# Mixture-of-experts weights of a fused four-layer kernel: a ring of five slots of two chunks in place of four

## The chip, the cores and the metric

One Trainium2 chip, all 8 cores. The batch of 16 is split over the cores, two batch entries on each, and every core runs the same program on its own entries with a copy of all the weights. The time is the device time of the slowest core in microseconds (us). The kernel before takes 618.8 us, the median of three runs (617.79 to 619.77).

## The reference, cut to what matters

Eight residual steps are computed in a row, each an attention against a context of 1444 tokens or a feed-forward layer. Three of the feed-forward layers are mixtures of experts. For the first of them:

```python
router_logits = jnp.einsum('bsh,he->bse', hidden_states, Wr)
topk_logits, selected = jax.lax.top_k(router_logits, TOP_K)
router_probs = jax.nn.softmax(topk_logits, axis=-1)
for e in range(NUM_EXPERTS):
    w_e = jnp.where(selected == e, router_probs, 0.0).sum(axis=-1, keepdims=True)
    g = jnp.clip(jax.nn.silu(jnp.einsum('bsh,hi->bsi', hidden_states, Wg[e])), -7.0, 7.0)
    u = jnp.einsum('bsh,hi->bsi', hidden_states, Wu[e])
    out = out + jnp.einsum('bsi,ih->bsh', g * u, Wd[e]) * w_e
```

The second has the same shapes (8 experts of 256 columns); the third has 32 experts of 96 columns, top 8. The layers in their order are: attention with 32 heads, mixture 0, wide attention, mixture 1, grouped attention, mixture 2, wide attention with projections and cached keys, and a quantised layer.

## The kernel before

Each layer is a stage with one function per engine. The stages are named a0 (32 heads), m0, w1, m1, g2, m2 (the three mixtures are m0, m1 and m2), p3 and w3 (last attention) and q3. Every engine runs the stages one after the other in program order, and semaphores tie the engines together. A core holds 200 tokens (two entries of 100), so every expert is computed for all 200 tokens and weighted by the router.

A mixture walks over chunks of 128 inner columns: 16 chunks in m0, 16 in m1 and 24 in m2, 56 in all. For a chunk TensorE runs eight matmuls for gate and up (`project`, line 1070), ScalarE a tanh (line 1109), VectorE two products (lines 1189 and 1196), GpSimd the product with the router's weight (line 1139), and TensorE, three chunks later, four matmuls back (`fold`, line 1077). In m2 every second chunk has four transposes more, which spread the router's weights (line 1059). `d_done` counts the folded chunks.

The weights of two chunks (a group) come in one DMA of 768 KB, 6144 bytes to a partition. `ExpertWeights` (line 961) holds a ring of `SLOTS` groups in SBUF, and the 28 groups of all three mixtures run through it in one sequence. SyncE (SP) issues every DMA of the kernel on one queue. In a0's `prefetch` (line 945) it issues the first `SLOTS` groups, behind the inputs of a0 and ahead of the router weights `Wr` and of `c1.load`, which brings the context values for w1 (two of 1280 KB in rows of 1 KB, and four smaller ones). After that, each mixture's `run_sp` (line 1028) waits until a group is folded and loads the next group of the sequence into the slot that came free; where the sequence has ended, `load` issues nothing. So a group is issued `SLOTS` groups ahead of its use.

Other loads stand in the same loop, behind the group that was just issued (`loads`): m0 has the mask at group 0 and the grouped attention's weights at 4 and 7; m2 has `ww.load` at group 2 (six DMAs, five of them matrices of 256 KB for the last attention) and `c3.load` at group 8 (the context values again). `project` waits for its group's semaphore at every even chunk. Behind the W tensor lie all the other SBUF tiles, at offsets that follow from its size.

Of the kernel before, what the change touches and what calls it, by code (L numbers as in the profile page):

```python
# [70 lines left out]
class Signal:  # L71


    def __init__(self, sem, base):
        self.sem, self.base = sem, base
# [41 lines left out]
def wait(eng, sem, value):  # L117

    if isinstance(value, int) and value <= 0:
        return  # L120
    if isinstance(sem, Signal):
        eng.wait_ge(*sem(value))
    else:
        eng.wait_ge(sem, value)
# [804 lines left out]
def heads32(k, x_dram, WqT_dram, ctxT_dram, WkvT_dram, Wr_drams, weights, room, soon):  # L929
# [10 lines left out]
    def prefetch(sp):  # L940
        sp.dma_start(Wq[:], WqT_dram.rearrange("(c p) n -> p c n", p=P)).then_inc(wq_in, 16)
        sp.dma_start(Wkv[:], WkvT_dram.rearrange("(c p) n -> p c n", p=P)).then_inc(wkv_in, 16)
        for n, (b, at) in enumerate(((0, slice(0, MOFF[PIECE])), (0, slice(MOFF[PIECE], M)), (1, slice(0, M)))):
            sp.dma_start(ctxT[:, b, :, at], ctxT_dram[b].rearrange("(c p) m -> p c m", p=P)[:, :, at]).then_inc(ctx_in[n], 16)
        for n in range(SLOTS):
            weights.load(sp)
# [7 lines left out]


GROUP = 2
SLOTS = 4
RING = GROUP * SLOTS


class ExpertWeights:
# [3 lines left out]
    def __init__(self, k, drams):  # L965
        self.W = k.sb("W", [P, SLOTS, GROUP, 3 * D])
        self.arrived = [k.nc.alloc_semaphore(name=f"w_arrived{n}") for n in range(SLOTS)]
        self.groups = [dram[n] for dram in drams for n in range(dram.shape[0])]
        self.loaded = 0

    def load(self, sp):

        n = self.loaded
        if n < len(self.groups):
            sp.dma_start(self.W[:, n % SLOTS], self.groups[n]).then_inc(self.arrived[n % SLOTS], 16)
            self.loaded += 1

    def wait(self, eng, n):
        eng.wait_ge(self.arrived[n % SLOTS], 16 * (n // SLOTS + 1))

# [1494 lines left out]
```

## Time and profile before

| what | value |
|---|---|
| time, median of three runs | 618.8 us (617.79 to 619.77) |
| profiled execution, its own time | 618.88 us |
| its span, first to last instruction of the slowest core (core 4) | 616.9 us |
| spans of the eight cores | 608.0 to 616.9 us |
| TensorE matmul busy | 584.4 us (95%) |
| VectorE / ScalarE / GpSimd busy | 71% / 57% / 11% |
| moved by DMA | 40.30 MB, mean 65 GB/s |

The page describes the slowest core of one profiled execution. The share of busy time is a mean over stages with different limits. The chain of work that ended last tells which engine or transfer set the time at each moment; the timeline shows single pieces of work with the idle time before them and what ended it, and the views by windows show the granted clock of TensorE (1.00 is 2.4 GHz, 0.50 is 1.2 GHz) and what the DMA engines moved.

### The profile page before, as it was taken

Reading aid. Unit: us, or ns where it says so; the run is one execution under the profiler, and the core shown is the slowest. Engines: PE = TensorE matmul, PEld = TensorE weight load, DVE = VectorE, ACT = ScalarE, POOL = GpSimd, SP = SyncE. Lnnn points to the kernel's source line nnn. Section 1 sums busy time; section 2 is a strip of 40 time slices with the busy share of each in tenths; the row PEclk is TensorE's granted clock in tenths of the full one; section 3 lists DMA queues with packets and bytes.
Section 4 is the critical chain, followed back from the end, with each engine's and each line's share of the span. In section 5 each row is a group of like instructions: output and inputs, shape, how many; then the busy total and the mean of one; then the engine's idle time right before and its main releaser. Section 6 shows DMA issues by size and latency. Waiting matters only on the chain.

```text
span 616.9 us, 17030 instructions; the slowest of 8 cores (608.0 to 616.9 us)
## 1 busy us (share of the span) xinstructions
PE 584.4 (95%) x7037; PEld 455.2 (74%) x7037; DVE 435.6 (71%) x1122; ACT 351.4 (57%) x779; POOL 70.2 (11%) x117
## 2 busy tenths in 40 slices
PE   8889999988999999999999999999999989979995
PEld 5457776768996899554578886555788879979774
DVE  6858998855347466698788886997898865335446
ACT  4868888883323332587677775776777733213340
POOL 3211422200330023000000000000000002223000
PEclk9989999998999999999999999999999999989999
DMA  8940000000367516400000000000000000767200
GB/s 236 309 117 4 4 4 4 5 5 1 122 220 266 171 52 202 157 1 1 0 2 1 1 3 1 1 1 1 2 1 2 1 3 6 201 201 230 58 4 14
DMA packets 17606, 40.30 MB, mean 65 GB/s; under 512 B 1938, under 2 KB 12054, under 8 KB 17274
## 3 DMA queue, kind: packets, MB, share of 16 engines
q1 hardware_dynamic: 17530, 39.22, 20.4%
q8 instruction: 56, 0.92, 0.6%
q14 instruction: 20, 0.16, 0.1%
HBM read 39.01 MB, written 0.20 MB: 64 GB/s over the span
## 4 chain that ended last, share of the span: by engine, by line
PE 76%; DVE 11%; ACT 5%; DMA 4%; issue 3%; SPq 0%; DVEq 0%; ACTq 0%
PE psum L1070 12%; PE psum L1955 8%; PE psum L1897 7%; PE psum L1978 7%; PE psum L1077 6%; PE psum L683 5%; PE psum L666 5%; PE psum L1964 4%; PE psum L630 4%; DVE g_least L2168 3%; DMA h_ctxT<-in_ctxT 2%; PE psum L1991 2%; PE psum L1916 2%; PE psum L1943 2%; PE psum L1550 2%
## 5 line engine op out<-in xcount | busy, mean ns | idle before, releaser
L1070 PE MATMUL psum<-XT,W 128*128 128x200 f32 x448 | 87.3, 341 | 3.1 <-DMA W<-in_L_W 3.1
L755 ACT ACTIVATE a_pr<-psum 128x800 f32<-128x800 f32 (+1 forms) x96 | 76.7, 832 | 17.0 <-PE psum L666 16.1
L1139 POOL TENSOR_TENSOR m_h<-m_hu,m_WB 128x200 f32<-128x200 f32 x56 | 37.6, 675 | 405.0 <-ACT m_WB L1123 355.6
L1070 PEld LDWEIGHTS psum<-XT,W 128*128 128x128 f32 x448 | 77.6, 195 | 3.5 <-DMA W<-in_L_W 3.4
L2066 ACT ACTIVATE g_pr<-psum,g_nb,g_pos 100x512 f32<-100x512 f32 x64 | 60.4, 947 | 16.7 <-DVE g_least L2168 16.7
L1955 PE MATMUL psum<-g_KT,g_QT 128*100 128x512 f16 (+1 forms) x288 | 69.1, 367 | 0.6 <-DVE g_QT L2152 0.6
L1897 PE MATMUL psum<-g_Wkv,ctx_parts 128*128 128x512 f16 (+1 forms) x288 | 68.8, 379 | 0.7 <-DVE g_V L2158 0.7
L2077 ACT ACTIVATE g_pt<-psum 128x400 f16<-128x400 f32 (+2 forms) x128 | 48.6, 416 | 29.0 <-PE psum L1964 26.5
L1109 ACT ACTIVATE m_th<-psum 128x200 f32<-128x200 f32 x56 | 18.9, 337 | 75.5 <-PE psum L1070 75.5
L683 PE MATMUL psum<-a_pr,h_vs 128*9 128x100 f32 (+1 forms) x1536 | 57.3, 251 | 4.2 <-issue 4.2
L1189 DVE SCALAR_TENSOR_TENSOR m_a<-m_th,psum 128x200 f32<-128x200 f32 x56 | 20.2, 361 | 56.6 <-ACT m_th L1109 56.5
L666 PE MATMUL psum<-h_qbd,a_kt 128*32 128x400 f16 (+1 forms) x736 | 53.9, 338 | 2.6 <-ACT a_pr L755 1.9
L2168 DVE TENSOR_SCALAR_CACHE_REDUCE g_least<-psum,g_neg,g_mx 100x512 f32<-100x512 f32 x64 | 48.7, 762 | 9.9 <-PE psum L1955 5.8
L1978 PE MATMUL psum<-g_pt,g_V 128*128 128x200 f16 (+1 forms) x576 | 54.7, 249 | 0.0
L1978 PEld LDWEIGHTS psum<-g_pt,g_V 128*128 128x128 f16 (+1 forms) x576 | 50.1, 98 | 4.7
L2176 DVE SCALAR_TENSOR_TENSOR g_pt<-psum,g_pt 128x400 f16<-128x400 f32 (+2 forms) x128 | 51.3, 458 | 1.5 <-ACT g_pt L2077 1.5
L683 PEld LDWEIGHTS psum<-a_pr,h_vs 128*9 128x9 f32 (+1 forms) x1536 | 40.6, 91 | 15.1 <-issue 7.9
L1964 PE MATMUL psum<-ident,g_pr 100*128 100x100 f32 (+1 forms) x384 | 48.8, 250 | 2.0 <-DVE g_pt L2176 1.5
L1964 PEld LDWEIGHTS psum<-ident,g_pr 100*128 100x128 f32 (+1 forms) x384 | 40.6, 137 | 12.4 <-issue 3.8
L1897 PEld LDWEIGHTS psum<-g_Wkv,ctx_parts 128*128 128x128 f16 (+1 forms) x288 | 28.7, 101 | 26.1 <-DVE g_V L2158 1.7
L1077 PE MATMUL psum<-m_h,W 128*128 128x200 f32 x224 | 47.0, 339 | 0.0
L1955 PEld LDWEIGHTS psum<-g_KT,g_QT 128*100 128x100 f16 x288 | 33.0, 124 | 16.5 <-DVE g_QT L2152 1.6
(278 smaller groups left out, 977.7 us busy)
## 6 DMA issues: line engine op xcount, KB each, us to landing
W<-in_L_W SPq DMA_DIRECT2D x28, 768.0 KB, 5.3
c_values<-in_ctx SPq DMA_DIRECT2D x4, 1280.0 KB
g_Wq<-in_L_Wq SPq DMA_DIRECT2D x1, 2048.0 KB, 16.1
g_Wo<-in_L_Wo SPq DMA_DIRECT2D x1, 2048.0 KB, 20.8
h_ctxT<-in_ctxT SPq DMA_DIRECT2D x1, 1444.0 KB, 15.3
h_ctxT<-in_ctxT SPq DMA_DIRECT2D x1, 932.0 KB, 10.8
c_values<-in_ctx SPq DMA_DIRECT2D x8, 82.0 KB
h_Wkv<-in_L_WkvT SPq DMA_DIRECT2D x1, 512.0 KB, 6.9
```

The costliest lines, as they stand in the source:

```text
L666: last = nc.tensor.matmul(k.psum[rows, SC + 2 * (r % 2) + g % 2, 0:4 * S], kt[:, n % 2, g, rows], qbd[:, b, g, :, :].rearrange("p h n -> p ...
L683: last = nc.tensor.matmul(k.psum[32 * h:32 * h + HD0 + 1, PV + g // 4, (g % 4) * S:(g % 4 + 1) * S], vs[0:MSZ[t], n % VS, 4 * g + h, :], p ...
L755: nc.scalar.activation(pr[0:m, n % 2, r, :, :], k.psum[0:m, bank:bank + 2, 0:4 * S], ACT.Exp).then_inc(exp_done, 1)
L1070: last = nc.tensor.matmul(k.psum[:, at + c % BUF, 0:T], weights.gate_up(first + c, n, w), k.XT[:, w, :], start=(w == 0), stop=(w == DC - 1))
L1077: last = nc.tensor.matmul(k.psum[:, Y, o * T:(o + 1) * T], weights.down(first + c, o), h[:, c % BUF, :], start=(c == 0 and o == 0), stop=( ...
L1897: last = nc.tensor.matmul(out, k.context.parts[:, b, x, c, MOFF[t]:MOFF[t] + m], gw.Wkv[:, kv, y, c, :], start=(c == 0 and j == 0), stop=( ...
L1955: last = nc.tensor.matmul(k.psum[0:S, SC + g, 0:n], QT[:, q, h, :], KT[:, key, h // GRP, g * BANK:g * BANK + n], start=(j == 0), stop=(j = ...
L1964: last = nc.tensor.transpose(k.psum[0:MSZ[t], TR + g, (t % TB) * S:(t % TB + 1) * S], pr[:, h % 2, MOFF[t]:MOFF[t] + MSZ[t]], k.ident[0:S, ...
L1978: last = nc.tensor.matmul(k.psum[:, OUT, 0:2 * S], V[0:MSZ[t], v, t, g * HD2:(g + 1) * HD2], pt[0:MSZ[t], p % 2, x, t, :, :].rearrange("p ...
L2066: nc.scalar.activation(pr[:, h % 2, at], k.psum[0:S, SC:SC + NS, :].rearrange("p g n -> p (g n)")[:, at], ACT.Exp, scale=gw.pos[0:S, 0:1], ...
L2168: nc.vector.tensor_scalar(least[:, 0:n], k.psum[0:S, SC + g, 0:n], gw.neg[0:S, 0:1], mx[:, h % 2, g - 1:g] if g else None, ALU.mult, ALU.m ...
L2176: last = nc.vector.scalar_tensor_tensor(lo, src, P_GROW, hi, ALU.mult, ALU.subtract)
```

## The change

One constant: the ring has five slots, so it holds ten chunks in place of eight. Everything else follows from it: SP issues five groups in a0's `prefetch` in place of four, each group later is issued one group earlier with respect to its use, the last load of m2's loop issues nothing, there is one more semaphore, and W takes 6144 bytes more in each partition, which moves all tiles that lie behind it. The number of groups that are loaded stays 28.

```diff
 GROUP = 2
-SLOTS = 4
+SLOTS = 5
 RING = GROUP * SLOTS
```

## Rows read from the trace of the kernel before

**Rows 1.** Spans and mean granted TensorE clock of four cores

```profile
core 0: 614.0 us, clock 0.995
core 1: 611.4 us, clock 0.995
core 4: 616.9 us, clock 0.990
core 6: 614.2 us, clock 0.995
```

**Rows 2.** Chain that ended last, core 4: share of the span by engine

```profile
PE 76%; DVE 11%; ACT 5%; DMA 4%; issue 3%; SPq 0%; DVEq 0%; ACTq 0%
```

**Rows 3.** The same chain in order of time (start, us, what), in m2

```profile
535.24 9.89 DMA W<-in_L_W
```

**Rows 4.** Timeline, core 4, DMA issues of SP in m2: start, us, line, what

```profile
521.95 9.19 SPq L975 DMA_DIRECT2D W<-in_L_W  x3
535.24 1.59 SPq L975 DMA_DIRECT2D W<-in_L_W  x1
539.67 0.34 SPq L975 DMA_DIRECT2D W<-in_L_W  x1
```

**Rows 5.** Timeline, core 4, PE: gate and up matmuls of chunks 11 to 16

```profile
535.39 1.54 PE L1070 MATMUL psum<-XT,W 128*128 128x200 f32 x8
537.45 1.52 PE L1070 MATMUL psum<-XT,W 128*128 128x200 f32 x8
539.82 1.54 PE L1070 MATMUL psum<-XT,W 128*128 128x200 f32 x8
545.17 2.21 PE L1070 MATMUL psum<-XT,W 128*128 128x200 f32 x8 [3.13 <-DMA W<-in_L_W]
549.18 1.69 PE L1070 MATMUL psum<-XT,W 128*128 128x200 f32 x8
551.38 1.52 PE L1070 MATMUL psum<-XT,W 128*128 128x200 f32 x8
```

**Rows 6.** Timeline, PE, chunk 14 on cores 0, 1 and 6

```profile
544.20 1.62 PE L1070 MATMUL psum<-XT,W 128*128 128x200 f32 x8 [2.03 <-DMA W<-in_L_W]
539.56 2.22 PE L1070 MATMUL psum<-XT,W 128*128 128x200 f32 x8 [1.89 <-DMA W<-in_L_W]
543.98 1.62 PE L1070 MATMUL psum<-XT,W 128*128 128x200 f32 x8 [2.31 <-DMA W<-in_L_W]
```

**Rows 7.** Timeline, core 4, DVE, the gate's first product of chunk 17

```profile
555.77 0.36 DVE L1189 SCALAR_TENSOR_TENSOR m_a<-m_th,psum 128x200 f32<-128x200 f32 x1 [0.44 <-ACT m_th L1109]
```

**Rows 8.** Timeline, core 4: SP in a0; PE's router matmuls of m0

```profile
3.70 3.10 SPq L975 DMA_DIRECT2D W<-in_L_W  x4
148.82 0.84 PE L1043 MATMUL psum<-Wr,XT 128*100 128x8 f32 x8
```

**Rows 9.** Core 4 by windows: from:to, length, busy, PEclk, DMA share, GB/s

```profile
16.00:20.00 4.00, 3.70 (x68) 1.95 (x64) 3.69 (x8) 3.40 (x7) 0.94 (x3) 1.00 0.98 347
34.00:38.00 4.00, 1.58 (x56) 1.29 (x48) 3.61 (x9) 0.96 (x2) 0.86 (x2) 0.93 0.57 162
38.00:42.00 4.00, 4.00 (x54) 2.62 (x50) 0.00 (x0) 2.92 (x6) 0.00 (x0) 0.64 0.14 46
```

**Rows 10.** Timeline, PE in a0: core 4 twice, core 0, core 5

```profile
29.42 0.35 PE L666 MATMUL psum<-h_qbd,a_kt 128*32 128x400 f16 x4 [0.54 <-issue]
36.75 0.44 PE L683 MATMUL psum<-a_pr,h_vs 128*9 128x100 f32 x11 [2.42 <-issue]
38.12 0.68 PE L683 MATMUL psum<-a_pr,h_vs 128*9 128x100 f32 x11 [3.24 <-issue]
35.22 0.44 PE L683 MATMUL psum<-a_pr,h_vs 128*9 128x100 f32 x11 [0.22 <-issue]
```

**Rows 11.** Core 4, DMA queues (packets, MB, share): 16 to 18 and 34 to 36 us

```profile
q8 instruction: 1, 0.02, 2.9%
...
q8 instruction: 1, 0.02, 3.8%
```

## The prediction, made before the changed kernel was run

> **What bounds the kernel now.** Four views carry this, read in this order. The spans of the cores come first, since the time is that of the slowest: core 4 with 616.9 us, cores 6 and 0 behind it with 614.2 and 614.0 [rows 1]. Then the chain that ended last: TensorE makes up 76% of it and DMA 4% [rows 2], so an extra buffer can pay only where TensorE stands waiting for a transfer. Of the 28 loads of W the chain goes through one, 9.89 us long, issued at 535.24 us in m2 [rows 3]. The timelines show what this load is. SP issues three groups until 531.14, then the weights of the last attention, and only at 535.24 the next group of W [rows 4]. TensorE computes chunk 13 at 539.82, stands still for 3.13 us, and starts chunk 14 at 545.17, when that group has landed [rows 5]. The view of W's tile names no other wait for it. The last view is the start of a0, where the change puts one load more into a stretch with full DMA engines; TensorE waits there for "issue", that is for nothing that the profile names [rows 10].
>
> **Part 1: the group behind the big load.** m2 finds four of its groups in the ring (chunks 0 to 7), and its loop loads group 4 after group 0 is folded, 5 after 1, 6 after 2, and 7 after 3. `ww.load` stands behind the third. So group 7, needed by chunk 14, is the one that queues behind 1.4 MB (five matrices of 256 KB and a bias). With five slots, chunks 0 to 9 are there at the start of m2, the loop loads 5, 6, 7 ahead of `ww.load`, and the group behind it is 8, needed by chunk 16. Chunk 14's weights are then issued 4.4 us earlier, in the third place of the row that starts at 521.95 [rows 4]. What has that place now is used at 537.45, without a wait [rows 5], four microseconds ahead of chunk 14. The wait goes.
>
> What it is worth on core 4 is read from the starts of the chunks. Undisturbed, an even chunk starts 2.06 us after the odd one ahead of it (537.45 after 535.39), and an odd one 2.37 us after the even one (539.82 after 537.45), as the spread of the router's weights comes in between [rows 5]. From chunk 13 to 16 that is 2.06 + 2.37 + 2.06 = 6.49 us. The trace has 551.38 - 539.82 = 11.56. So 5.07 us are lost: 3.29 before chunk 14, and 1.78 in chunks 14 and 15, whose eight matmuls took 2.21 and 1.69 us against 1.52 to 1.54 [rows 5]. TensorE ran part of them at its lower clock after it had stood still, and with the wait this loss goes as well.
>
> What is late next? Group 8 takes the place of group 7: issued at 535.24 and landed just ahead of 545.17. Without the wait chunk 16 starts at 539.82 + 6.49 = 546.31, so 1.1 us remain on core 4, more on the others, whose waits were shorter [rows 3, 5, 6]. Group 9 is issued at 539.67 [rows 4] and needed at 546.31 + 4.43 = 550.74; in the trace it was there for chunk 16 at 551.38, and the transfers ahead of it were over by 545.17, so it is in time. VectorE rounds a weight matrix beside chunks 13 to 22; its smallest idle time there was 0.44 us before chunk 17, at full pace behind the wait [rows 7]. So it follows a TensorE that never stops.
>
> **The slowest core after it.** Core 4: 616.9 - 5.07 = 611.8. Core 0 waited 2.03 us and core 6 waited 2.31 us [rows 6]; taken off their spans, these give at most 612.0 and 611.9, somewhat less since their chunk 14 took 1.62 us. Core 1 waited 1.89 us, ran at the lower clock as core 4 did, and ends at 609.5 or earlier. So three cores end together near 611.8, and core 4's gain counts almost in full, but nothing beyond it.
>
> **Part 2: one load more at the start.** SP's four issues of W took 3.10 us [rows 8], so the fifth puts all that is behind it on the queue off by about 0.8 us in issue and by its transfer time: 786 KB at 347 GB/s [rows 9] are 2.3 us. Behind it are `Wr`, needed at 148.82 [rows 8], and the values for w1, later still: more than 100 us of cover. Ahead of it are the inputs of a0. So no data is late.
>
> What has no cover is TensorE's own instructions. They come as DMA packets of 16 KB on queue q8. On core 4 one moved between 34 and 36 us [rows 11]; TensorE ran dry at 34.3 and went on at 36.75, after a wait of 2.42 us for "issue" [rows 10]. The same instruction waited 3.24 us on core 0 and 0.22 us on core 5. Then the clock fell: 0.93 in the window from 34 and 0.64 in that from 38, which is (0.07 + 0.36) x 4 = 1.7 us [rows 9]. A first such wait, 0.54 us, stands at 29.42 [rows 10]. While the big rows of W were moving, a q8 packet at 16 to 18 us held up nothing [rows 11, 10].
>
> With five groups the stretch of W is 2.3 us longer and the rows of 1 KB behind it come 2.3 us later. The packet for 29.42 then falls among W's big rows, and the next one earlier into the 1 KB rows than before. The trace doesn't show this order, so I bound it. Below: both waits go, and core 4 gains 0.54 + 2.42 + 1.7 = 4.7 us. Above: the waits end where they now end in the stream of data, 2.3 us later. I take zero: the cores that start in the same way differ by 3.0 us in this wait (0.22 to 3.24), more than the shift, and with eight cores the slowest is one that was hit.
>
> The Trainium skill, "Runtime: NRT & Kernel Launch", section "Instruction fetch mechanics", has an engine fetch its next 16 KiB block while it executes the current one, so that crossing a block is mostly hidden; by that, part 2 costs exactly nothing, the sum stays as it is, and rivals 2 and 4 below have no chance. This case's trace disagrees at this place: 2.42 us of waiting with the packet among the values' rows [rows 10, 11].
>
> **Part 3: what costs nothing.** The number of loads is the same; m2's last one moves to the start, which takes 768 KB from ahead of `c3.load`. TensorE executes the same instructions. One semaphore more is set by DMAs only. All tiles behind W move by 6144 bytes in each partition; no row tells of a time that depends on an address, so zero, and I know of no sign for it.
>
> **The sum.** The profiled execution took 618.88 us, 2.0 above its span and equal to the median of the runs (618.8). 611.8 + 2.0 = 613.8 us, or 0.8% less than before.
>
> **The rivals.**
>
> 1. The start gains too. Where the instruction packets of a0 get through as on core 5, cores 0, 4 and 6 lose up to 4.7 us more, and cores like core 1 set the end: 609.5 at most. That gives 609.6 to 612.5 us. For it: the first wait's packet falls among rows that let one through before. Against it: eight cores must all be spared.
> 2. The start loses. The waits for instructions stretch with the data, 2.3 us: 613.8 + 2.3 = 616.1, somewhat more if a second core's clock falls (1.7): up to 617.5. For it: the packet that came at 34 to 36 us came as the 1 KB rows were ending. Against it: core 5 had it earlier, in the midst of them.
> 3. The wait moves instead of going: group 8, still behind the matrices, misses chunk 16. The slack is 1.1 us on core 4; from there on each us late is a us lost, with 1.7 of clock. A landing 2 us later gives 613.8 + 0.9 + 1.7 = 616.4. Against it: the same bytes stand ahead of it as ahead of group 7 now.
> 4. Slower than before. Place: a0, TensorE's instructions under the longer transfer. Price: a wait as the longest on record, 3.24 us, at a second and a third block, each with the clock's 1.7: 2 x 4.9 = 9.9 on top, 623.7 us. It decides from 5 us on, where it eats up the gain. For it: TensorE goes through a block in about 5 us (29.42 to 34.3), and with 2.3 us more data a further packet falls under it. Against it: after the 1 KB rows thin out at 36 us, no core waits again.
>
> **How the numbers follow.** Forecast, 612.5 to 615: 0.47. Rival 1: 0.25. Rival 2: 0.14. Rival 3: 0.06. Rival 4: 0.05. Something that no row shows, such as the moved addresses: 0.03. About 0.3% (1.9 us) is what a measurement of this kernel can tell from no change, so faster means below 616.9. The forecast, rival 1 and most of rivals 2 and 3 are there: 0.85. Within 0.3% lie the rest of rivals 2 and 3 and part of rival 4: 0.10. Slower: 0.05. The range reaches from the middle of rival 1 to the far part of rival 2: 610.3 to 617.0.
>
> **What would show it.** Right: no wait for W before chunk 14 or 16 on any core, 6.5 us from chunk 13 to 16, clock 1.00 there, and SP's group behind the matrices used at chunk 16. Part 2 shows in the waits for issue between 28 and 42 us on all cores and in the time at which m0's first chunk starts: where this moves by more than 1.5 us on the slowest core, zero was the wrong choice. The prediction is wrong if chunk 16 waits, or if another core, which this profile shows ahead, is held up in a0.

## The result, and the profile after

The kernel with five slots takes 614.12 us (median of five executions, 611.71 to 614.29), the kernel before beside it on the same chip 619.77 us (617.79 to 622.39). The ratio is 0.9895 with a 95% interval of 0.9864 to 0.9926; the prediction, 613.8 of 618.88 us, was 0.9918. In many executions of the experiments some pairs of cores had a granted clock of 0.81 for about 160 us from m0 on, in every kernel, that before the change among them; times below are of executions without this, and means over cores are of cores that kept their clock.

The spans of the cores in the profiled execution, against [rows 1]:

```profile
core 0: 609.3 us, clock 0.994
core 1: 607.2 us, clock 0.998
core 2: 609.8 us, clock 0.993
core 4: 609.7 us, clock 0.994
core 6: 608.6 us, clock 0.994
```

Cores 0, 4 and 6 came down by 4.7, 7.2 and 5.6 us. This execution is the shortest of the five. In the others the slowest core had 612.2, 612.3, 612.2 and 611.3 us, and it was another one each time: 2, 1, 6, 4 and 7 in the order of the executions.

The chain that ended last, core 2, against [rows 2]: TensorE rose from 76% to 77%, DMA fell from 4% to 3%.

```profile
PE 77%; DVE 12%; ACT 5%; issue 3%; DMA 3%; SPq 0%; DVEq 0%; ACTq 0%
```

The view of W's tile names what the engine that reads W was waiting for (releaser, us, times):

```profile
its engine sat idle before it (us, times) until:
  POOL m_h L1139: 1.2, 5
```

No line for a DMA stands there, nor on any other core. The wait for W is gone. SP's timeline in m2 and TensorE's chunks 13 to 16, core 2, against [rows 4] and [rows 5] (start, us, engine, line, what):

```profile
520.14 9.19 SPq L975 DMA_DIRECT2D W<-in_L_W  x3
529.37 0.44 SPq L1302 DMA_DIRECT2D ww_KTq<-in_L_kernelT  x1
...
533.43 1.26 SPq L975 DMA_DIRECT2D W<-in_L_W  x1
```

```profile
538.01 1.54 PE L1070 MATMUL psum<-XT,W 128*128 128x200 f32 x8
...
540.07 1.52 PE L1070 MATMUL psum<-XT,W 128*128 128x200 f32 x8
...
542.45 1.54 PE L1070 MATMUL psum<-XT,W 128*128 128x200 f32 x8
...
544.50 1.52 PE L1070 MATMUL psum<-XT,W 128*128 128x200 f32 x8
```

From chunk 13 to 16 it is 544.50 - 538.01 = 6.49 us, on all eight cores; before it was 11.56 on core 4. Group 8, issued at 533.43 behind the matrices, landed 9.8 us later, at 543.2, and was used at 544.50: 1.3 us to spare on this core. On core 4 the same load landed 9.1 us after 533.35 and chunk 16 came at 544.42: 2.0 us. On core 0 it took 10.8 us, landed at 543.71 and was used at 543.98. That left 0.3 us, the least of the eight cores; the most was 3.1 us.

The start of a0 is where things moved without being wanted. Five of TensorE's waits for "issue" there, on cores 0, 1, 2 (two) and 4, against [rows 10]:

```profile
42.71 0.40 PE L644 MATMUL psum<-ident,a_ks 128*32 128x128 f16 x15 [2.25 <-issue]
...
35.54 0.44 PE L683 MATMUL psum<-a_pr,h_vs 128*9 128x100 f32 x11 [2.14 <-issue]
...
29.56 0.35 PE L666 MATMUL psum<-h_qbd,a_kt 128*32 128x400 f16 x4 [0.26 <-issue]
...
36.05 0.44 PE L683 MATMUL psum<-a_pr,h_vs 128*9 128x100 f32 x11 [1.59 <-issue]
...
36.18 0.44 PE L683 MATMUL psum<-a_pr,h_vs 128*9 128x100 f32 x11 [0.27 <-issue]
```

The first wait, at 28 to 30 us, stands on six of eight cores (0.26 to 1.29 us); before, on all eight (0.54 to 1.91). The second, near 36 us, has 2.14 at most in place of 3.24. A third, at 40 to 43 us, stands on six cores (0.33 to 2.25 us); before, on core 1 alone (0.33 us).

Core 4 gained 7.2 us where 5.07 were forecast. 5.07 came in m2, as worked out. The rest has two parts: 0.4 us at the start of m0 and in the tail, and 1.7 us in m0's first chunks, where core 4 ran in part at the lower clock before the change and not after it; core 2 did so in both executions. Windows at the start of m0 (from:to, length, busy of PE, PEld, DVE, ACT, POOL, then PEclk, DMA share, GB/s), core 4 before:

```profile
146.00:150.00 4.00, 2.98 (x26) 2.63 (x26) 1.84 (x15) 2.00 (x4) 0.00 (x0) 1.00 0.00 0
150.00:154.00 4.00, 4.00 (x16) 4.00 (x15) 3.08 (x18) 0.55 (x2) 0.00 (x0) 0.57 0.00 0
```

Core 4 after, then core 2 after:

```profile
146.00:150.00 4.00, 2.98 (x26) 2.63 (x25) 1.84 (x15) 2.00 (x4) 0.00 (x0) 1.00 0.00 0
150.00:154.00 4.00, 4.00 (x27) 3.97 (x26) 3.55 (x19) 1.22 (x4) 0.00 (x0) 1.00 0.00 0
...
146.00:150.00 4.00, 3.85 (x21) 3.69 (x22) 2.27 (x22) 1.31 (x2) 0.00 (x0) 0.72 0.00 0
```

From 146 to 150 us core 4 was as busy in both, and the clock fell after it in the one execution and not in the other. Two of the eight cores had such a fall at the start of m0 in either execution, 2 and 4 before and 2 and 6 after. So the 1.7 us are taken as chance and not as the change's work, though no run shows what decides it.

Core 4's waits for "issue" in a0 fell from 2.96 to 0.60 us, and yet its m0 began only 0.2 us earlier (149.33 in place of 149.52). TensorE stood still 1.61 us for VectorE, where it had been 0.40, and its granted clock was 0.88 from 16 to 28 us, where it had been 1.00:

```profile
23.61 0.63 PE L644 MATMUL psum<-ident,a_ks 128*32 128x128 f16 x32 [1.61 <-DVE a_ks L836]
```

This is not tied to the fifth load: a kernel with four groups at the start has it too (1.42 us and 0.90, core 0 of the run "Only W's size" below).

### The profile page after: what moved, and what is told of

Same layout as the page of the kernel before. It is cut to its first block, busy times and chain, and to the rows that moved or that the text cites. A ratio compares the mean times of both kernels' runs of the same rounds, so it can differ in the third digit from the quotient of the medians.

```text
span 609.8 us, 17031 instructions; the slowest of 8 cores (607.2 to 609.8 us)
## 1 busy us (share of the span) xinstructions
PE 580.2 (95%) x7037; PEld 451.2 (74%) x7037; DVE 435.4 (71%) x1122; ACT 351.4 (58%) x779; POOL 70.3 (12%) x117
## 4 chain that ended last, share of the span: by engine, by line
PE 77%; DVE 12%; ACT 5%; issue 3%; DMA 3%; SPq 0%; DVEq 0%; ACTq 0%
PE psum L1070 12%; PE psum L1955 8%; PE psum L1897 8%; PE psum L1978 7%; PE psum L1077 6%; PE psum L666 5%; PE psum L1964 4%; PE psum L683 4%; PE psum L630 4%; DVE g_least L2168 3%; DMA h_ctxT<-in_ctxT 3%; PE psum L1991 2%; PE psum L1916 2%; PE psum L1943 2%; PE psum L1550 2%
## 5 line engine op out<-in xcount | busy, mean ns | idle before, releaser
L666 PE MATMUL psum<-h_qbd,a_kt 128*32 128x400 f16 (+1 forms) x736 | 51.9, 334 | 2.5 <-ACT a_pr L755 2.0
## 6 DMA issues: line engine op xcount, KB each, us to landing
h_ctxT<-in_ctxT SPq DMA_DIRECT2D x1, 932.0 KB, 11.1
```

Of the source, the lines that this page charges most:

```text
L666: last = nc.tensor.matmul(k.psum[rows, SC + 2 * (r % 2) + g % 2, 0:4 * S], kt[:, n % 2, g, rows], qbd[:, b, g, :, :].rearrange("p h n -> p ...
```

## The experiments

Two questions were asked. Is the gain the load that stood behind the matrices, and nothing else (the first five runs)? And is the start of a0 worth nothing, as the prediction took it (the others)? The kernel before had a mean span over cores of 611.9 to 612.7 us in the four series of runs, with single cores up to 619.9; the kernel after had 609.4 in the first result and 608.3 and 607.9 in two repeats, with single cores up to 612.5.

**Four slots, the matrices apart.** `ww.load`'s matrices go one by one behind groups 3 to 6, in place of all behind group 2.

```diff
-    def load(self, sp):
+    def load(self, sp, part):
+        if part:
+            W, src = ((self.Wq, self.Wk, self.Wv, self.Wo)[part - 1], self.drams[part - 1])
+            sp.dma_start(W[:], src.rearrange("(c p) n -> p c n", p=P)).then_inc(self.w_in, 16)
+            return
...
-        for W, src in zip((self.Wq, self.Wk, self.Wv, self.Wo), self.drams):
-            sp.dma_start(W[:], src.rearrange("(c p) n -> p c n", p=P)).then_inc(self.w_in, 16)
...
-        m2 = mixture(k, "m2", room(free, WEIGHTS), g2, k.Wr[2], k.wr_in, weights, 32, 32, 8, 96, loads={2: ww.load, 8: c3.load}, beside=ww)
+        m2 = mixture(k, "m2", room(free, WEIGHTS), g2, k.Wr[2], k.wr_in, weights, 32, 32, 8, 96, loads={**{2 + n: (lambda sp, n=n: ww.load(sp, n)) for n in range(5)}, 8: c3.load}, beside=ww)
```

> The ring keeps four slots; the matrices of the last attention are no longer issued together behind group 2 of m2, but one after each of the groups 3 to 6 (the quantised layer's matrix and bias stay at 2). So the start of a0 is that of the kernel before, and no group of W has more than 360 KB ahead of it. Theory (the gain is the wait of one group behind 1.4 MB, wherever that is cured): no wait for W in m2, 6.5 us from the start of chunk 13 to that of chunk 16 on every core where the kernel before has 7.9 to 11.6, and a time like that of the five slots, 613 to 615 us. Rival (four slots are too short a lead for m2 as such): waits of 1 us or more stay before some chunk from 12 to 18, and the time stays above 617.

The two times are 611.69 and 611.97 us, over 1 us less than was expected; the mean over cores is 608.1. SP and then TensorE on core 7, the slowest:

```profile
533.56 0.33 SPq L975 DMA_DIRECT2D W<-in_L_W  x1
533.93 0.43 SPq L1304 DMA_DIRECT2D ww_Wq<-in_L_WqT  x1
537.99 0.33 SPq L975 DMA_DIRECT2D W<-in_L_W  x1
```

```profile
538.14 1.54 PE L1070 MATMUL psum<-XT,W 128*128 128x200 f32 x8
540.20 1.52 PE L1070 MATMUL psum<-XT,W 128*128 128x200 f32 x8
542.57 1.54 PE L1070 MATMUL psum<-XT,W 128*128 128x200 f32 x8
544.63 1.52 PE L1070 MATMUL psum<-XT,W 128*128 128x200 f32 x8
```

Chunk 14 doesn't wait and the stretch is the same 6.49 us. So four slots are enough: it is what stood ahead of group 7 that counted, not the depth of the ring.

**Only W's size.** Four slots are used, but W is allocated with five, so all tiles behind it lie where the change puts them.

```diff
-        self.W = k.sb("W", [P, SLOTS, GROUP, 3 * D])
+        self.W = k.sb("W", [P, SLOTS + 1, GROUP, 3 * D])
```

> The kernel before with W allocated 6144 bytes per partition longer and nothing else changed, so all tiles behind W lie as in the kernel after. Theory: the time of the kernel before within 0.3%, and m2's wait as there. If the moved addresses have a part in the result, more than 2 us away from it.

617.82 us, a ratio to the kernel before of 0.9998 (0.9974 to 1.0022). Chunk 14 waits on all cores, 1.1 to 3.7 us; chunks 13 to 15 on core 5, the slowest:

```profile
536.63 1.54 PE L1070 MATMUL psum<-XT,W 128*128 128x200 f32 x8
...
542.50 3.04 PE L1070 MATMUL psum<-XT,W 128*128 128x200 f32 x8 [3.65 <-DMA W<-in_L_W]
...
547.33 2.03 PE L1070 MATMUL psum<-XT,W 128*128 128x200 f32 x8
```

The moved addresses cost and bring nothing, within the quarter of a per cent that the interval leaves.

**Only the start.** Four slots, and one more load of 768 KB behind them in a0's `prefetch`, into a place that nobody reads.

```diff
+        sp.dma_start(weights.W[:, SLOTS], weights.groups[SLOTS]).then_inc(weights.more, 16)
         for Wr, dram in zip(k.Wr, Wr_drams):
             sp.dma_start(Wr[:], dram.rearrange("(c p) n -> p c n", p=P)).then_inc(k.wr_in, 16)
         soon(sp)
+        sp.wait_ge(weights.more, 16)
...
-        self.W = k.sb("W", [P, SLOTS, GROUP, 3 * D])
+        self.W = k.sb("W", [P, SLOTS + 1, GROUP, 3 * D])
+        self.more = k.nc.alloc_semaphore(name="w_more")
```

> The kernel before with a ring of four slots, and one more DMA of 768 KB in a0, right behind the four, into a fifth slot that nothing reads; the tiles behind W lie as in the kernel after. Theory: m2's wait stays as in the kernel before (chunk 13 to 16 takes 7.9 to 11.6 us), and the time is that of the kernel before within 1.5 us. Rival 1: faster by 1.5 us or more, since the waits for instructions in a0 get shorter. Rival 2: slower by 1.5 to 2.5 us, since they move with the data.

615.49 and 617.57 us; mean over cores 611.7, as before. On core 6 a0's third wait is there, and so is m2's wait before chunk 14 (line 1073 of this kernel):

```profile
42.00 0.40 PE L644 MATMUL psum<-ident,a_ks 128*32 128x128 f16 x15 [2.25 <-issue]
...
542.03 2.55 PE L1073 MATMUL psum<-XT,W 128*128 128x200 f32 x8 [3.71 <-DMA W<-in_L_W]
```

m2's wait stays on every core (1.8 to 3.7 us), so the load at the start doesn't remove it. In a0 the third wait stands on three cores (1.43 to 2.25 us) and the second is 1.59 us at most. The third wait isn't made by the load alone, as four groups have it on two cores of the run with the matrices apart (0.33 and 1.43 us). The two times lie 3.3 and 1.2 us below the median of the kernel before (618.81), the second of them inside its range (617.11 to 619.12). The mean over cores doesn't move: with two values this stays unsettled.

**The fifth load late.** Five slots, but the fifth group is issued in m0, behind the first group folded there, so a0's start is that of four slots.

```diff
-        for n in range(SLOTS):
+        for n in range(SLOTS - 1):
             weights.load(sp)
...
             weights.load(sp)
+            if first == 0 and n == 0:
+                weights.load(sp)
```

> Five slots, but the fifth group is issued in m0, behind the first folded group, together with the next one; so the start of a0 is that of the kernel before and everything from m1 on is that of the kernel after. Theory (the longer start costs and gains nothing on the slowest core): the same as the kernel after within 1.5 us, 612.5 to 615.5, with no wait for W in m2. Rival 1 of the prediction (the fifth load at the start is itself a gain): 1.5 us or more slower than the kernel after, 616 or more. Rival 2 (it is a loss that the gain hides): faster than the kernel after by more than 1.5 us, 612 or less.

614.35 us, a ratio of 0.9931 (0.9912 to 0.9951); mean over cores 608.5. No chunk waits for W. SP on core 0 issues the two loads together in m0, and TensorE on the same core has the long second wait in a0, as before the change:

```profile
161.98 2.05 SPq L975 DMA_DIRECT2D W<-in_L_W  x2
```

```profile
38.88 0.68 PE L683 MATMUL psum<-a_pr,h_vs 128*9 128x100 f32 x11 [3.51 <-issue]
```

So the gain is there without the load at the start. Whether a part of it is missing the intervals leave open: with the load at the start the ratio was 0.9895 (0.9864 to 0.9926).

**The wait put back.** Five slots, and the first three loads of `c3.load`, 1440 KB, moved up behind the matrices at group 2, so that group 8 has twice as much ahead of it.

```diff
-    def load(self, sp):
+    def load(self, sp, first=0, end=B):
...
-        for b in range(B):
+        for b in range(first, end):
...
-        m2 = mixture(k, "m2", room(free, WEIGHTS), g2, k.Wr[2], k.wr_in, weights, 32, 32, 8, 96, loads={2: ww.load, 8: c3.load}, beside=ww)
+        m2 = mixture(k, "m2", room(free, WEIGHTS), g2, k.Wr[2], k.wr_in, weights, 32, 32, 8, 96, loads={2: lambda sp: (ww.load(sp), c3.load(sp, 0, 1)), 8: lambda sp: c3.load(sp, 1)}, beside=ww)
```

> The kernel after, with the first three of the six context-value loads of c3 (1440 KB) taken from behind group 8 of m2 to behind the matrices at group 2, ahead of the fifth of m2's loads of W. Theory: the wait comes back one group later than in the kernel before, at chunk 16, and none stands before chunk 14. In the kernel after the group for chunk 16 landed 1.0 to 2.6 us ahead of its use; 1440 KB at 300 to 370 GB/s take 4 to 5 us, so a wait of 1.5 to 4 us on each core, with up to 1.7 of clock on some: 615.5 to 619. Rival (five slots cover a wait of any kind here): no wait, the time of the kernel after.

622.10 us (one time), mean over cores 616.9. No chunk up to 15 waits, and chunk 16 waits on all eight cores, 4.57 to 7.05 us. SP, then chunks 15 and 16 of TensorE, on core 2, the slowest:

```profile
534.49 1.14 SPq L1261 DMA_DIRECT2D c_values<-in_ctx  x1
535.68 7.17 SPq L1264 DMA_DIRECT2D c_values<-in_ctx  x2
542.89 14.60 SPq L975 DMA_DIRECT2D W<-in_L_W  x4
```

```profile
544.34 1.54 PE L1070 MATMUL psum<-XT,W 128*128 128x200 f32 x8
...
553.45 3.01 PE L1070 MATMUL psum<-XT,W 128*128 128x200 f32 x8 [6.89 <-DMA W<-in_L_W]
```

The place is that of rival 3, and so is the way in which the time goes: wait, and then matmuls at the lower clock (3.01 us in place of 1.52). The size was missed: a wait of 1.5 to 4 us and a time of 615.5 to 619 us were expected from the bytes. What came later was the issue: the two loads of 82 KB held SP for 7.17 us, and group 8 was issued at 542.89, nearly as late as it lands otherwise. From there it took 10.5 us to land, little more than the 9.8 of the kernel after. Whether SP was held by the bytes in front of it was not tried.

**The values for w1 apart.** Five slots, and the context values that `prefetch` loads behind W and `Wr` (24 tiles, rows of 1 KB) are issued tile by tile through a0, four tiles to every three steps of a0's keys.

```diff
     def run_sp(sp):
         start.sp(sp)
+        for n, piece in enumerate(later):
+            sp.wait_ge(kv_done, 6 + 3 * n // 4)
+            piece(sp)
...
-        soon(sp)
...
+    def pieces(self):
+        def piece(b, t):
+            return lambda sp: sp.dma_start(self.values[0:MSZ[t], b, t, :],
+                                           self.ctx_dram[b][MOFF[t]:MOFF[t] + MSZ[t], :]).then_inc(self.values_in[b], 16)
+        self.full = 16 * MT
+        return [piece(b, t) for b in range(B) for t in range(MT)]
...
-            pe.wait_ge(cx.values_in[b], 48)
+            pe.wait_ge(cx.values_in[b], cx.full)
```

> The kernel after, with w1's context values issued in 24 pieces of 82 to 128 KB through a0, each behind a further tile of keys, in place of six DMAs in a row at the start. Theory (what a0 loses on the slowest core are waits for TensorE's instructions behind the rows of 1 KB, and the clock that falls after them): no wait for issue above 0.6 us after 31 us on any core, m0's first chunk at 144 to 147 us on all cores where the kernel after has 146 to 149, and 608 to 611.5 us. Rival (the waits belong to something else in a0, or the slowest core is held up elsewhere): waits of 1 us or more stay between 31 and 43 us, and the time is that of the kernel after within 1 us.

> Five slots with the values in 24 pieces, once more, beside the kernel after on one chip: 608 to 611.5 us, 2 us or more below the kernel after, if a0's waits for instructions are what sets the slowest core of the kernel after; within 1 us of it if they are not.

One time, 610.75 us; the means over cores in the two runs are 606.5 and 607.1, against 608.3 and 607.9 for the kernel after beside them. m0's first chunk starts at 145.0 and 144.9 us (mean of eight cores), against 147.0 and 146.9. The second and the third wait of a0 are gone on every core. What is left is the first one; SP and TensorE on core 0:

```profile
33.13 83.73 SPq L1262 DMA_DIRECT2D c_values<-in_ctx  x24
```

```profile
29.44 0.35 PE L669 MATMUL psum<-h_qbd,a_kt 128*32 128x400 f16 x4 [0.81 <-issue]
```

At 29.44 no value has been issued, and TensorE still ran dry. So the load of the values in one burst makes the waits from 34 us on, worth some 2 us at the start of m0, and the first wait has another cause. That the rows are of 1 KB is not enough by itself, as the pieces have the same rows. At the end of the kernel 1.8 and 0.8 us are left of the 2, by the means over cores. The second run gave no time that can be compared, so whether the time falls by 2 us or more stays open.

In m2 a wait that neither expectation had is back. Chunk 16 waits for its group on core 1 of the first run (line 1072 of this kernel):

```profile
542.25 1.62 PE L1072 MATMUL psum<-XT,W 128*128 128x200 f32 x8 [0.53 <-DMA W<-in_L_W]
```

The order of the loads in m2 is that of the kernel after. The load took 11.3 us here, and that core's clock was 1.00.

**The router's weights apart too.** The same kernel, with the three `Wr` loads (small rows) moved behind the last tile of values. If their rows held the packet for 29 us, the first wait goes; if W's own rows do, it stays.

```diff
-        for Wr, dram in zip(k.Wr, Wr_drams):
-            sp.dma_start(Wr[:], dram.rearrange("(c p) n -> p c n", p=P)).then_inc(k.wr_in, 16)
-        soon(sp)
...
+    soon = soon + [router(Wr, dram) for Wr, dram in zip(k.Wr, Wr_drams)]
```

> As the run with the values in pieces, with the three loads of router weights (rows of 32 and 128 bytes) behind the last piece as well. Theory: the first wait, at 28 to 30 us, goes too, 0.3 to 1.3 us on the cores that have it; the time is the same as with the values in pieces or up to 1 us faster. Rival: the wait stays, since the big rows of W delay the instructions as well; then no difference.

611.13 us (one time), mean over cores 606.5. The first wait stays on six of eight cores, 0.16 to 0.81 us; core 4:

```profile
30.04 0.35 PE L669 MATMUL psum<-h_qbd,a_kt 128*32 128x400 f16 x4 [0.81 <-issue]
```

The rival held. Only a0's inputs and W are on the queue by then, so it is W's big rows that are left as the cause. A packet of instructions moved at 26.0 to 28.0 us on these cores, as the last group came in; where one group fewer is loaded (the next run) it moved at 24.5 to 27.0.

**Four slots with both cures.** The kernel before, with the matrices apart and the values apart, as in the two diffs above.

> Four slots as in the kernel before, with the matrices of the last attention spread over the groups 3 to 6 of m2 and w1's values in 24 pieces through a0. If the fifth slot is only one of two cures for the group behind the matrices, and the pieces are the cure for a0, this has neither wait: no wait for W in m2, none for issue above 0.6 us after 31 us, and 608 to 611.5 us, the same within 1 us as five slots with the values in pieces. If the fifth slot does more than that, it is slower than those by over 1 us.

> Four slots with the matrices spread in m2 and the values in pieces in a0, once more, for its time beside the kernel before: 608 to 611.5 us against 617 to 620, with neither of the two waits.

Neither run gave a time that can be compared. The means over cores are 606.1 and 606.0 us, m0's first chunk starts at 144.5 us in both, and no chunk of m2 waits for W on any core. In a0 the waits for issue up to 43 us are gone but for one of 0.16 us (core 2 of the second run, at 28.96): the first wait goes here too, where the stream of W ends one group earlier. Spans of four cores of the first of the two:

```profile
core 0: 606.6 us, clock 0.994
core 1: 603.4 us, clock 0.996
...
core 4: 606.5 us, clock 0.997
core 5: 606.4 us, clock 0.994
```

The order of the loads alone gives as much as the fifth slot and the order together (606.5 and 607.1), at 6144 bytes a partition less. That it beats the kernel after in the time of a whole execution is not shown.

**The kernel after, twice more.**

> The kernel after once more, on the chip of these runs: 613 to 615 us, no wait for W in m2, and waits for issue in a0 on other cores than in its first profile, as these differ by chance from one execution to the next.

> The kernel after, beside the two other runs on one chip, as what they are compared with: 612 to 615 us, with no wait for W in m2 and waits for issue in a0.

The times are 612.29, and 612.81 and 614.54 us, as in the first result; 612.29 is 0.7 us less than was expected. In the last of these core 4 is the slowest with 612.5 us, and its second wait in a0 is as long as the longest before the change:

```profile
38.91 0.68 PE L683 MATMUL psum<-a_pr,h_vs 128*9 128x100 f32 x11 [3.24 <-issue]
```

So five groups at the start don't do away with this wait; which core it hits differs by execution. In the same execution a weight load of chunk 16 on core 2 waited for W, which was not expected: group 8 took 11.1 us to land.

```profile
542.46 1.31 PEld L1070 LDWEIGHTS psum<-XT,W 128*128 128x128 f32 x8 [0.25 <-DMA W<-in_L_W]
```

## Why the prediction was right, and where it was not

**Part 1, the wait for group 7: right in place and size.** 11.56 us from chunk 13 to 16 became 6.49 on every core, so the 5.07 us of core 4 were all there. That the load behind the matrices is the cause is shown from four sides: the matrices apart bring the same gain without the fifth slot, the fifth load late brings it without the start, the start alone leaves the wait, and more bytes ahead of group 8 bring the wait back at chunk 16, the place that the prediction named as the next one.

**The slack of group 8: mis-sized, and no wait in part by luck.** The prediction had 1.1 us on core 4 and more on the others, because their waits had been shorter. It was 2.0 on core 4, but 0.3 on core 0, and in a repeat core 2 had none left and waited 0.25 us. The landing was carried over from a trace in which that issue came at 535.24 and landed after 9.89 us; after the change the same load took 7.2 to 10.8 us on the eight cores, and on core 0 10.8 in place of 8.8. With the values apart, and the same loads ahead of group 8 in m2, chunk 16 did wait 0.53 us on one core, and less than 0.2 us was left on two more. With four slots and the matrices apart no chunk of m2 waited on any core in three runs, and in the first of these each group from chunk 10 on landed 1.0 us or more ahead of its use. So rival 3 was nearer than its chance of 0.06 says, and the fifth slot takes the wait away with little to spare.

**The slowest core after it: the size right, in part by luck.** "Three cores near 611.8" did not come about in the profiled execution (609.8), but in the other four the slowest had 611.3 to 612.3. The reason was too narrow: the prediction took cores 4, 0 and 6 as the slow ones, but the slow core was another in each of the five executions, by the waits in a0 and the clock falls that it happened to have.

**Part 2, the start: zero held on balance, by another way than argued.** m0's first chunk (mean of eight cores) starts at 148.3 us before, and at 147.6, 146.2 and 148.0 in the other kernels with four groups at the start and the values in one piece (W's size, the matrices apart, the fifth load late): 147.5 us on the mean. With five groups there it is 147.5, 147.0 and 146.9 in the kernel after, 146.1 with the start alone and 147.3 with the wait put back: 147.0. Half a us is well under the spread between runs of one kind. The sign that the prediction set, 1.5 us on the slowest core, doesn't decide: core 4 moved by 0.2 us, while from the slowest core before (149.52) to the slowest after (core 2, 147.71) it is 1.8. And the lower bound, 4.7 us on core 4 once both waits go, did not come though they nearly went, since other losses took their place.

**The step that failed.** The prediction said that the packet for 29.42 would now fall among W's big rows, and took it from a packet at 16 to 18 us that such rows let one through; rival 1 rested on that. The first wait stayed on six of eight cores with five groups, and again with the values and the router's weights out of the way. It also read that no core waits again once the 1 KB rows thin out at 36 us. Core 1 did, 0.33 us before 40.38; and this third wait stood on 20 of the 40 cores traced with five groups and the values in one piece (up to 2.80 us), against 3 of 32 with four groups. What it said of the second wait, that it belongs to the values' rows, was right as far as the runs go: with the values spread, no wait from 34 to 43 us is left on any core.

**The Trainium skill at this place.** TensorE's waits for "issue" reached 2.25 us in the profiled execution after the change and 3.51 in the kernel with the fifth load late, and those after 31 us went when the values were spread. The Trainium skill, "Runtime: NRT & Kernel Launch", section "Instruction fetch mechanics", has the fetch of the next block mostly hidden; under the bulk loads of a0 the runs disagree. The Trainium skill, "DMA: Bandwidth & Descriptors", section "Queues, rings and completion order", lets each DMA engine go round its queues by packets, from which one would infer that an instruction packet waits for no more than a packet of each other queue; how long one stood in line no run here shows, only that TensorE ran dry by up to 3.5 us.

**The rivals.** Rival 2 (the start loses, 616.1 us or more) and rival 4 (slower) did not come about: none of the eight times of the kernel after, repeats included, is above 614.54 us. Six of them lie in the forecast's 612.5 to 615 us, two in rival 1's 609.6 to 612.5 (611.71 and 612.29). Rival 3, chunk 16 late, came in the kernel after only as the 0.25 us on one core of a repeat, on every core with 1440 KB more ahead, and on one core with the values apart. Whether the start gains a little on the slowest core, which is what rival 1 says, stays open.

## What to carry to other kernels

Where one wait for a ring's load stands out, look for what is queued ahead of that load before making the ring deeper: here 1.4 MB of matrices stood there in one block, and issuing them one by one gave the same gain with no more SBUF, and its smallest margin in m2 was 1.0 us, where the fifth slot left 0.3 in one execution and none in another. Then work out which load takes the freed place, and its slack on every core, because that is where the wait comes back. And a burst of loads that is early for its data can still be late for the engine's own instructions: spread it over the time in which it isn't needed yet.

## What the hardware showed that was not expected

- TensorE ran out of instructions while bulk loads ran: 0.2 to 3.5 us at a time in a0 with the values in one burst. With only a0's inputs and W's rows of 6144 bytes on the queue it was 0.8 us at most.
- SP was held by the issue of a small load: 7.17 us for two of 82 KB behind the matrices and 1280 KB of values, where a load of W of 768 KB takes it 0.33 us in a quiet stretch.
- The granted clock at the start of m0 was 0.57 from 150 to 154 us in one execution and 1.00 in another, on core 4 after the same 2.98 us of work in the four microseconds ahead. What decides it was not tried.
